# Layer two's DRAM rows by partition and block, six whole planes, one spread expert, and a result in four pieces

### What does this kernel compute?

```python
# layer one: per-batch LoRA projection, then a top-2 mixture of 8 experts (relu), x = x + ...
# layer two: gated MLP of the batch's expert (b, l, h = its output's shape), then expert choice:
n = b * l                                  # 1024 tokens
k = min(max(int(n * C / e), 1), n)         # C = 2, e = 8: 256 tokens for each expert
xt = x.reshape(n, h)
S = jax.nn.sigmoid(xt @ Wg).T
G, I = jax.lax.top_k(S, k)                 # each expert picks its 256 best tokens
ex = xt[I]
hid = gelu(einsum('ekh,ehf->ekf', ex, W1) + b1[:, None, :])
out = (einsum('ekf,efh->ekh', hid, W2) + b2[:, None, :]) * G[..., None]
new_x = zeros_like(xt).at[I.reshape(-1)].add(out.reshape(-1, h))
# the result is x + new_x
```

### What does the change do?

The DRAM rows of layer two are numbered 8 * partition + block instead of 128 * block + partition. So when `rows1` is written and a plane is read, each partition has one piece of 8 rows in DRAM (4,352 B and 4,096 B) in place of 8 separate rows. The computed indices follow, by the constants `prow` and `cval` and by the pattern of the iota. Expert 5 is scattered into a sixth plane, which is zeroed and loaded like the others; the spread is left with the two halves of expert 6. Their sum stands in four banks of 256 columns each, and the result is added and stored in four pieces of 128 KB instead of two of 256 KB. The rows of the result itself keep their order.

```diff
-SPREADS = 4
-PLANES = 5
+SPREADS = 2
+PLANES = 6
...
+    put("prow", NC * p[:, None])
...
-    put("cval", P * np.arange(NC)[None, :])
+    put("cval", np.arange(NC)[None, :])
...
-        SUM_BANKS = (5, 3)
+        SUM_BANKS = (5, 3, 0, 1)
+        PIECE = NC // len(SUM_BANKS)
...
-            load(rows1.rearrange("(c p) d -> p c d", p=P), row[:], rows1_written)
+            load(rows1.rearrange("(p c) d -> p c d", p=P), row[:], rows1_written)

             for e in range(PLANES):
                 sp.wait_ge(added[e], 16 * min(NH, SCATTERS - NH * e))
-                load(part[e].rearrange("p (c d) -> p c d", d=C), plane[e].rearrange("(c p) d -> p c d", p=P), part_in[e])
-            for g in range(2):
+                load(part[e].rearrange("p (c d) -> p c d", d=C), plane[e].rearrange("(p c) d -> p c d", p=P), part_in[e])
+            for g in range(len(SUM_BANKS)):
                 sp.wait_ge(out_ready, g + 1)
-                load(out.rearrange("(c p) d -> p c d", p=P)[:, 4 * g:4 * g + 4], x1[:, 4 * g:4 * g + 4], out_done)
-            sp.wait_ge(out_done, 32)
+                load(out.rearrange("(c p) d -> p c d", p=P)[:, PIECE * g:PIECE * (g + 1)], x1[:, PIECE * g:PIECE * (g + 1)], out_done)
+            sp.wait_ge(out_done, 16 * len(SUM_BANKS))
...
-            pool.iota(iota_t, [[1, T]], base=0, channel_multiplier=0,
+            pool.iota(y0[:, NC:2 * NC], [[1, NC], [NC, P]], base=0, channel_multiplier=0,
...
                     for c in range(NC):
-                        mm = pe.matmul(bank[SUM_BANKS[c // 4]][:, P * (c % 4):P * (c % 4) + P], spread1h[n][:, P * c:P * c + P],
-                                       y1[:, e % Y1_RING, h], start=(n == 0 and c % 4 == 0), stop=(n == SPREADS - 1 and c % 4 == 3))
-                        if n == SPREADS - 1 and c % 4 == 3:
+                        if n == 0 and c // PIECE == 3:
+                            pe.wait_ge(y1_ready, NH * SPARSE - 2)
+                        at = P * (c % PIECE)
+                        mm = pe.matmul(bank[SUM_BANKS[c // PIECE]][:, at:at + P], spread1h[n][:, P * c:P * c + P],
+                                       y1[:, e % Y1_RING, h], start=(n == 0 and c % PIECE == 0),
+                                       stop=(n == SPREADS - 1 and c % PIECE == PIECE - 1))
+                        if n == SPREADS - 1 and c % PIECE == PIECE - 1:
                             mm.then_inc(summed, 1)
...
-                           scale=const("pcol")).then_inc(hlfv_ready[0], 1)
+                           scale=const("prow")).then_inc(hlfv_ready[0], 1)
...
-            for g in range(2):
+            for g in range(len(SUM_BANKS)):
                 v.wait_ge(summed, g + 1)
-                v.tensor_tensor(acc[:, 512 * g:512 * g + 512], acc[:, 512 * g:512 * g + 512], bank[SUM_BANKS[g]][:],
-                                ALU.add).then_inc(out_ready, 1)
+                now = acc[:, P * PIECE * g:P * PIECE * (g + 1)]
+                v.tensor_tensor(now, now, bank[SUM_BANKS[g]][:, 0:P * PIECE], ALU.add).then_inc(out_ready, 1)
```

More of the change, by code:

```diff
@@ L60 @@
 AX = mybir.AxisListType
-_WIDTHS = [("ident", P), ("tri", P), ("iota", P), ("rev", E), ("pcol", 1), ("lt", NC * E), ("le", E),
+_WIDTHS = [("ident", P), ("tri", P), ("iota", P), ("rev", E), ("pcol", 1), ("prow", 1), ("lt", NC * E), ("le", E),
            ("slotj", NPAIR), ("dval", K * NC), ("cval", NC), ("same", P), ("coarse", 2), ("steps", STEPS), ("below", STEPS)]
@@ L223, in adaln_moe @@
         iota_t = y0[:, NC:2 * NC].rearrange("p c d -> p (c d)")
-        spread1h = [w2_sb[:, 3 * T:4 * T], y0[:, 2 * NC:3 * NC].rearrange("p c d -> p (c d)"), hT[:].rearrange("p r f -> p (r f)"), w2_sb[:, T:2 * T]]
+        spread1h = [w2_sb[:, 3 * T:4 * T], y0[:, 2 * NC:3 * NC].rearrange("p c d -> p (c d)"), hT[:].rearrange("p r f -> p (r f)")]
         idx1f = sb("idx1f", [P, SPREADS])
```

### What did one profiled run look like?

The page is one execution under the profiler, slowest core; times in us unless marked ns, Lnnn a source line. Parts: engine busy times, 40 slices in busy tenths (PEclk is TensorE's granted clock), DMA queues, the critical chain, the costliest instruction groups (busy, mean ns, idle before and its releaser), DMA issues.

```text
span 156.9 us, 3524 instructions
## 1 busy us (share of the span) xinstructions
PE 143.2 (91%) x1082; PEld 122.6 (78%) x1082; DVE 90.0 (57%) x304; ACT 82.3 (52%) x247; POOL 58.2 (37%) x63
## 2 busy tenths in 40 slices
PE   7999919999998999999799999889997999999990
PEld 3848419999997799984389986657985898889990
DVE  0278565566555255533479887767442594844872
ACT  0497705777675565550158778885316244445000
POOL 0000277444277445444400000001577777773000
PEclk9999996999999999999999999999999999999999
DMA  5993413999999692111710970040022221657544
GB/s 154 369 415 134 113 52 76 396 383 395 390 396 336 194 347 87 33 53 34 223 47 0 368 302 5 0 130 19 18 51 56 57 55 51 184 163 192 166 106 134
DMA packets 19284, 26.22 MB, mean 167 GB/s; under 512 B 1986, under 2 KB 13634, under 8 KB 18882
## 3 DMA queue, kind: packets, MB, share of 16 engines
q1 hardware_dynamic: 16386, 21.73, 40.4%
q0 software_dynamic: 1792, 3.73, 7.8%
q10 hardware_dynamic: 1088, 0.52, 1.2%
HBM read 20.05 MB, written 5.93 MB: 166 GB/s over the span
## 4 chain that ended last, share of the span: by engine, by line
PE 51%; DMA 19%; POOL 10%; DVE 9%; issue 6%; ACT 2%; DVEq 0%; SPq 0%; POOLq 0%
PE bank L565 11%; PE bank L575 10%; PE bank L642 6%; PE bank L731 5%; DMA xs<-rows,gidx 5%; DMA plane<-x_sb,idx 4%; DMA w_sb<-plane 3%; POOL xg L447 3%; POOL plane L454 3%; PE bank L477 3%; PE bank L609 3%; PE bank L618 2%; POOL picked L426 2%; DMA rows<-c_tok 2%; POOL xs L421 2%
## 5 line engine op out<-in xcount | busy, mean ns | idle before, releaser
L839 ACT ACTIVATE hT<-bank,w_now 128x128 f32<-128x128 f32 x92 | 26.3, 368 | 13.9 <-PE bank L565 13.9
L565 PE MATMUL bank<-xg,w_now 128*128 (+1 forms) x184 | 26.0, 287 | 0.0
L421 POOL DMA_INDIRECT xs<-rows,gidx x16 | 15.8, 986 | 27.1 <-DMA rows<-c_tok 18.2
L575 PE MATMUL bank<-w_sb,hT 128*128 (+1 forms) x184 | 24.5, 276 | 0.3 <-ACT hT L839 0.3
L916 ACT ACTIVATE h1T<-bank,c_sb 128x256 f32<-128x256 f32 x44 | 18.2, 472 | 12.5 <-PE bank L642 12.4
L565 PEld LDWEIGHTS bank<-xg,w_now 128*128 128x128 f32 x184 | 23.9, 203 | 0.5 <-issue 0.5
L575 PEld LDWEIGHTS bank<-w_sb,hT 128*128 128x128 f32 x184 | 22.4, 192 | 0.7 <-ACT hT L839 0.5
L731 PE MATMUL bank<-v_sb,h1T 128*128 128x128 f32 x176 | 22.6, 279 | 0.0
L731 PEld LDWEIGHTS bank<-v_sb,h1T 128*128 128x128 f32 x176 | 20.9, 192 | 1.2 <-ACT h1T L916 0.9
L426 POOL DMA_INDIRECT picked<-y,sidx x16 | 15.5, 966 | 14.0 <-DVE y L1089 12.8
L1083 DVE TENSOR_TENSOR yt<-bank,b_sb 128x128 f32<-128x128 f32 x23 | 6.7, 292 | 17.6 <-PE bank L575 15.4
(11 more groups left out here) (198 smaller groups left out, 224.4 us busy)
## 6 DMA issues: line engine op xcount, KB each, us to landing
v_sb<-in_v SPq DMA_DIRECT2D x16, 256.0 KB
cw_sb<-in_cond_w SPq DMA_DIRECT2D x8, 386.5 KB
plane<-y SPq DMA_DIRECT2D x5, 512.0 KB, 5.5
w_sb<-plane SPq DMA_DIRECT2D x5, 512.0 KB, 4.6
w_sb<-in_w SPq DMA_DIRECT2D x2, 1024.0 KB, 8.1
w_sb<-in_w SPq DMA_DIRECT2D x1, 1290.0 KB, 7.0
w_sb<-in_w SPq DMA_DIRECT2D x1, 774.0 KB, 4.4
rows<-row SPq DMA_DIRECT2D x1, 544.0 KB, 3.4
```

Of the source, the lines that this page charges most:

```text
L421: pool.indirect_dma_start(out=xs[:, b % RING], out_offset=None, in_=rows0, in_offset=rows_at(gidx, b)).then_inc(gathered[b % RING], 16)
L565: mm = pe.matmul(bank[2 + j % 2][:, P * f:P * f + P], w1_now[:, j % WB_RING, P * f:P * f + P], xsT[:, bass.ds((j - e) * P, P)], start=True ...
L575: mm = pe.matmul(bank[6 + j % 2][:, 0:C], hT[:, j % 2, P * f:P * f + P], w2_sb[:, bass.ds(e * (NF * C) + f * C, C)], start=(f == 0), stop= ...
L839: ins = act.activation(hT[:, j % 2, P * f:P * f + P], bank[2 + j % 2][:, P * f:P * f + P], ACT.Relu, bias=w1_now[:, j % WB_RING, F + f:F + ...
```

### How fast was the old version?

| what | value |
|---|---|
| measured, median of 3 | 159.84 us |
| the profiled execution: its time, its span | 158.72 us, 156.9 us |
| busy share of the span: TensorE, VectorE, ScalarE, GpSimd | 91%, 57%, 52%, 37% |
| the chain that ended last: TensorE, DMA, GpSimd, VectorE | 51%, 19%, 10%, 9% |
| DMA from 87 to 93 us (planes zeroed, weights loaded, packets over 512 B) | 398 GB/s |
| DMA from 147.8 to 151.2 us (planes 3 and 4 loaded) | share 0.92, 250 GB/s |

### What was expected?

A serial chain behind expert 5 was to bound the end: scatter landing 149.0 us, load 153.0 us, adds 155.8 us, less 0.3 us at the store, span near 158.5 us; carried to the median 161.2 us, range 158.6 to 163.6 us.

### What happened to the run time?

Run time went up by 1.0%.

The changed kernel takes 1.0101 times the kernel before, with a 95% interval from 1.0061 to 1.0141. The medians of 17 runs each are 159.71 and 158.55 us. The ratio leaves out the slow runs, those over 1.5% above the fastest of the same kernel, so it is not the ratio of these two medians. The profiled execution has a span of 158.3 us, against 156.9 us before. Runs of the kernel before range from 156.9 to 162.3 us, so single times of it can't be compared at this size; ratios and stretches within one trace can.

The account below looks back on a forecast made before the run.

Parts of the forecast that it names:

- Two branches ended together before: End of the kernel before: VectorE adds the last plane until 152.56 us, TensorE spreads four halves until 153.23 us.
- TensorE's branch leaves the path: End of the kernel: two spreads of about 1.8 us each leave TensorE, so its spreading ends near 150.4 us.
- The last scatter: Expert 5's second scatter on GpSimd: issued near 145.6 us, lands 3.4 us later beside two plane loads, at 149.0 us.
- The load of the sixth plane: After expert 5's last scatter: issue 0.4 us, load about 3.6 us instead of 4.3 us, landing at 153.0 us.
- The adds and the store: Kernel's end: addition 1.3 us, four final adds about 1.5 us, until 155.8 us; smaller last store returns some 0.3 us.
- The sum: Whole kernel: span near 158.5 us, 1.6 us or 1% more than before; about 161.2 us as measured median.
- The risk that the scatter would take 6.68 us: Expert 5's scatters at the end: they take the chain's 6.68 us, giving about 164.5 us; no chance of its own.
- The way to the faster side: Kernel's end: scatters land at 147.9 us on quiet queues, load takes 3.3 us, giving 159.3 us; no chance of its own.

### Why was the prediction right?

The main cause is that a plane for expert 5 puts a serial chain at the end, scatter, load, addition, whose last scatter can't be issued before expert 5's second half is scored at 144.83 us, and which ends later (153.99 us) than TensorE's four spreads did before (153.23 us). With that plane, and so expert 5's rows, left out the final adds started 2.9 us earlier, and the kernel took 0.9966 times the kernel before instead of 1.0101 times.

**Two branches ended together before.** The forecast had TensorE's spreads (until 153.23 us) and the added planes (until 152.56 us) as nearly equal ends, from which it follows that shortening one alone buys next to nothing. That held on the side that was tried: with the new row order alone the planes were added 2.3 us ahead of TensorE's last spread, and the kernel took 0.9998 times the kernel before (0.9953 to 1.0043). A first measurement of it gave 1.0118 and did not repeat, with the same distance of 2.3 us in its trace. TensorE's branch was not shortened alone.

**TensorE's branch leaves the path.** Its end was forecast near 150.4 us and is 150.77 us. The reason given, two spreads of 1.8 us less, makes 149.6 us by itself; the first spread had to wait 1.07 us for expert 6's scored rows, which the forecast did not name.

**The last scatter.** Forecast was an issue near 145.6 us and a landing at 149.0 us, 3.4 us later, as two plane loads would be moving. It was issued at 145.50 us and landed after 3.78 us, at 149.28 us, so the term was 0.4 us short. A scatter lands in 2.3 us on quiet queues, and this one took 5.94 us when the planes were read in pieces of 512 B. What it waited for was the loads: in that kernel none of its packets moved from 146.5 to 149.4 us, while 1,593 packets of the loads did. "DMA: Bandwidth & Descriptors", section "Queues, rings and completion order", of the Trainium skill says that each DMA engine takes turns between its queues a packet at a time. The trace does not agree: those 2.9 us, without one packet of the scatter between the loads', are no such turns, and the measurement decides. Why the scatter's packets stay back no run here shows.

**The load of the sixth plane.** Forecast was about 3.6 us, from a faster rate of long pieces, and 0.4 us for its issue. It took 3.36 us from the start of the issue. The durations that the forecast started from were counted from the start of the issue too, so the 0.4 us was counted twice, and the two terms were 0.6 us too long. With the same planes, spreads and pieces of the result, but pieces of 512 B in DRAM, the load took 3.98 us. The same page of the Trainium skill, section "Anatomy of one DMA", fits a transfer of GpSimd's path as 2.0 us plus the bytes over 436 GB/s, which would make an estimate of 3.2 us for 512 KB. The measured 3.36 us, on SyncE's path, is close to it. The page's table "Specifications" has 512 B as the least size for line rate. Here 4,096 B were still 0.62 us faster on a plane than 512 B, and the measurement decides.

**The adds and the store.** Forecast was a last add ending at 155.8 us and 0.3 us returned by the smaller last store. The last add ended at 155.43 us. From the last add to the end it is 2.9 us in both traces, so the 0.3 us was mis-sized: it is under 0.1 us. With the result in two pieces again the stretch from the first final add to the end was 4.3 us, as with four. The smaller last store lands 0.6 us sooner after its issue, but it is issued 0.5 us later after the last add, as SyncE is still issuing the others.

**The sum.** The span was forecast at 158.5 us, 1.6 us over the kernel before, and is 158.3 us, 1.4 us over. That it comes so near is in part luck: the scatter's 0.4 us too few and the store's 0.2 us too many returned were covered by the load's 0.6 us too many. The median was forecast at 161.2 us and is 159.71 us (159.84 and 1.6 us would be 161.4 us); most of that difference comes from where the forecast started, as three runs of the kernel before had a median of 159.84 us and 17 have 158.55 us. The risk that the scatter would take 6.68 us did not come true in the new row order, but it nearly does in the old one (5.94 us, in a kernel that took 1.0367 times the kernel before). The way to the faster side asked that it land in 2.3 us and the load in 3.3 us. The first happened when only expert 5's first half was scattered; the load then took 4.30 us beside plane 4's, and the kernel took 1.0045 times the kernel before.

### What carries over to other kernels?

Before work is moved from a busy engine to a path through DRAM, write down the last producer's time and add every landing behind it; here scatter, load and addition came to 8.5 us behind 145.50 us, against 3.6 us of matmuls saved. A faster transfer off the path buys nothing by itself, but it also shortens what waits in the queues behind it, and that can be the larger part. Where two branches end within a microsecond of each other, expect nothing from shortening one.

### What did the runs show of the hardware that was not expected?

- Reading the planes with one piece of 4,096 B per partition instead of eight of 512 B shortened the last scatter, in flight beside two loads, by 2.16 us, and the undisturbed load only by 0.62 us. Part of the 2.16 us is that the two loads were also issued earlier ahead of the scatter.
- A scatter of GpSimd issued beside two loads of SyncE did not share with them: for 2.9 us after GpSimd had issued it, 1,593 packets of the loads moved and none of the scatter. Its own 64 KB then moved in under 1 us.
- Storing the last 128 KB instead of the last 256 KB brought the end of the span less than 0.1 us closer, although the median landing of a store fell from 2.4 to 2.0 us: in the whole change SyncE issues four stores one behind the other, at 0.39 to 0.49 us each, and starts the last one 0.51 us after the last add. With two it starts 0.02 us after it (the kernel before) or 0.03 us (the changed kernel in two pieces).
